# Attention product of a cosformer layer: one 32x32 tile per head instead of a shared tile per pair of heads

### What is the reference?

```python
idx = pi / 2 * arange(1, L + 1) / L
q_ = concatenate([q * sin(idx), q * cos(idx)], -1)     # per head, 16 wide -> 32 wide
k_ = concatenate([k * sin(idx), k * cos(idx)], -1)
kv = einsum('nld,nlm->ndm', k_, v)                      # 32 x 16 per head
z = 1 / maximum(einsum('nld,nd->nl', q_, k_.sum(1)), 1e-4)
attn = einsum('nld,ndm->nlm', q_, kv) * z[:, :, None]
# x = x + layernorm(attn @ Wo.T + bo), where q = relu(xn @ Wq.T + bq), k likewise, v without relu
# x = x + layernorm(ffn(layernorm(x))), ffn: 256 -> 1024 -> 1024 -> 256 with +-1 weights and relu
```

### What does the change do?

Each head gets a 32x32 weight tile of its own: 16 input rows for sine, 16 for cosine; 16 output rows for numerators and 16 for the denominator repeated. An even head's and an odd head's tile have their halves in opposite order. The product of a chunk is 16 matmuls, one for each tile, none of which accumulates on another. So that a head's q stands on both 16-row halves, ScalarE writes q to a chunk buffer, SyncE stores it twice to DRAM and loads two tensors back, and GpSimd and VectorE each multiply one of them by a combined sine and cosine table. ScalarE copies the even heads' numerators out of PSUM (`keep_even`), VectorE merges the odd ones (`merge`), gathers the denominators of all heads into one 128x512 tile in four passes (`merge`, `even_den`), inverts it once (`invert`), spreads it again with two shuffles (`spread`) and multiplies (`quotients`). The rows of Wo are reordered by the host to match. The steps stand in new places in the rounds of ScalarE and VectorE.

```diff
     by = sc.reshape(2, NB, P, T)
-    rows = np.tile(by.transpose(1, 0, 3, 2).reshape(NB, 2 * CH), (B, 1))
+    row = np.tile(by.transpose(1, 0, 3, 2).reshape(NB, 2, 1, CH), (B, 1, HD, 1)).reshape(NCH, PW, CH)
+    rows = np.tile(row, (1, P // PW, 1))
     cols = np.ascontiguousarray(by.transpose(2, 1, 3, 0)).reshape(P, NB * T * 2)
     ident = np.eye(P, dtype=np.float32)
-    r, c = np.arange(P)[:, None] % PW, np.arange(PW)[None, :]
-    mask = (r // HD == c // HD).astype(np.float32)
+    r = np.arange(P) % PW
+    mask = np.stack([r // 8 == n for n in range(4)] + [r < HD, r >= HD], axis=1).astype(np.float32)
     return rows, cols, ident, mask
+
+
+def merged_rows():
+
+    k, c, r = np.meshgrid(np.arange(KE), np.arange(P // PW), np.arange(PW), indexing="ij")
+    turn = np.where(r < HD, k, KE + k)
+    return (k * P + (c - turn) % (P // PW) * PW + r).reshape(-1)
...
-        q_all = sb("q_all", [P, KE, L])
+        q_st = sb("q_st", [P, KE, CH])
+        q_dup = sb("q_dup", [P, 2, KE, CH])
...
-        kvn = sb("kvn", [P, KE, 2, PW])
-        kvd = sb("kvd", [P, KE, 2, PW])
-
-        pos_rows = sb("pos_rows", [P, 2, CH])
+        hm = sb("hm", [P, 2, KE, PW])
+        ssb = sb("ssb", [P, KE, 2, 3 * HD])
+        ssw = sb("ssw", [P, KE, 2, 3 * HD])
+
+        pos_rows = sb("pos_rows", [P, CH])
         qsc = (sb("qsc0", [P, 2, KE, CH]), sb("qsc1", [P, 2, KE, CH]))
         att = sb("att", [P, KE, CH])
+        num_e = sb("num_e", [P, KE, CH])
+        den = sb("den", [P, CH])
+        rec = sb("rec", [P, KE, CH])
...
+        low_half, high_half = mask[:, 4:5], mask[:, 5:6]
+        q_rows = nc.dram_tensor("q_rows", [NCH, 2 * P, KE * CH], F32, kind="Internal").ap()
...
             def load_rows(c):
-                src = rows_d[bass.ds(c, 1), :].to_broadcast([P, 2 * CH])
+                src = pick(rows_d, c)
                 after(sp, s_qs, c * KE)
                 after(sp, s_qc, c * KE)
-                sp.dma_start(pos_rows[:].rearrange("p s c -> p (s c)"), src).then_inc(s_rows, 16)
+                sp.dma_start(pos_rows[:], src).then_inc(s_rows, 16)
+                rows_c = pick(q_rows, c).rearrange("(g e r) f -> e g r f", e=2, r=PW)
+                sp.wait_ge(s_qst, c * 32 + 32)
+                for e in range(2):
+                    sp.dma_start(q_dup[:, e].rearrange("p k c -> p (k c)"), rows_c[e]).then_inc(s_qd, 16)
+
+            def store_q(a):
+                rows_a = pick(q_rows, a).rearrange("(m t r) f -> t m r f", t=2, r=HD)
+                sp.wait_ge(s_q, a * KE + KE)
+                for t in range(2):
+                    sp.dma_start(rows_a[t], q_st[:].rearrange("p k c -> p (k c)")).then_inc(s_qst, 16)
...
-            def attend(c, dens=wp):
-                for s in range(2):
-                    for d in range(4):
-                        head, bank_d = ((kvn, yp[0]), (kvn, yp[1]), (kvd, dens[0]), (kvd, dens[1]))[d]
-                        h = d % 2
-                        for i in range(P // PW):
-                            rows, cols = i * PW, (i + d) % (P // PW) * PW
-                            last = nc.tensor.matmul(
-                                bank_d[cols:cols + PW, :], head[rows:rows + PW, h, s, :],
-                                qsc[side(c)][rows:rows + PW, s, h, :], start=s == 0, stop=s == 1,
-                                tile_position=(rows, cols))
+            def attend(c, odd=wp):
+
+                for d, bank_d in enumerate((yp[0], yp[1], odd[0], odd[1])):
+                    for i in range(P // PW):
+                        rows, cols = i * PW, (i + d) % (P // PW) * PW
+                        last = nc.tensor.matmul(
+                            bank_d[cols:cols + PW, :], hm[rows:rows + PW, d // 2, d % 2, :],
+                            qsc[side(c)][rows:rows + PW, d // 2, d % 2, :], start=True, stop=True,
+                            tile_position=(rows, cols))
                 last.then_inc(s_atp, 1)
...
                 layer1(f, 2)
-                pe.wait_ge(s_den, c * G + 2 * G)
+                pe.wait_ge(s_nm, c * KE + 2 * KE)
...
                 layer1(f, 7)
-                pe.wait_ge(s_att, c * KE + 2 * KE)
+                pe.wait_ge(s_den, c * G + 2 * G)
                 layer2(f, 0)
...
-            def keep_q(a, pos, banks=wp):
+            def keep_q(a, banks=wp):
                 for h in range(KE):
                     act.wait_ge(s_qp, a * KE + h + 1)
-                    nc.scalar.activation(q_all[:, h, bass.ds(pos * CH, CH)], banks[h][:], ACT.Relu,
-                                         bias=bq_col[:, h:h + 1]).then_inc(s_q, 1)
+                    if h == 0:
+                        after(act, s_qst, a * 32)
+                    nc.scalar.activation(q_st[:, h, :], banks[h][:], ACT.Relu, bias=bq_col[:, h:h + 1]).then_inc(s_q, 1)
+
+            def keep_even(c):
+                act.wait_ge(s_atp, c + 1)
+                for k in range(KE):
+                    nc.scalar.activation(num_e[:, k, :], yp[k][:], ACT.Copy, scale=low_half).then_inc(s_ne, 1)
...
                 norm(ln_o, c, ob, ob, s_on)
+                keep_even(c + 1)
                 hidden(f, 10)
-                split_att(c + 1, 0)
                 scale_v(a, 0, pos, 2)
                 scale_v(a, 1, pos, 2)
                 hidden(f, 11)
                 std(ln_2, c)
                 norm(ln_2, c, ob, x1n, s_xn2)
                 scale_v(a, 2, pos, 2)
-                split_att(c + 1, 1)
                 hidden(f, 12)
                 scale_v(a, 3, pos, 2)
                 hidden(f, 13)
@@ -921,10 +971,12 @@
                     std(ln_a, a + 1)
                     norm_x(a + 1)
                 hidden(f, 14)
-                keep_q(a, pos)
+                keep_q(a)
                 hidden(f, 15)
                 if not last:
                     split_x(a + 1)
+                split_att(c + 1, 0)
+                split_att(c + 1, 1)
...
                     sums = acc[h][:, 0:2 * VW].rearrange("p (s c) -> p s c", s=2)
-                    nc.vector.tensor_copy(k_sum[:, h, :, :], sums[:, :, PW:VW]).then_inc(s_sum, 1)
-                    nc.vector.tensor_tensor(kvn[:, h, :, :], sums[:, :, 0:PW],
-                                            mask[:].rearrange("p (o c) -> p o c", o=1).to_broadcast([P, 2, PW]),
-                                            ALU.mult).then_inc(s_kvt, 1)
-                dve.wait_ge(s_sum, (b + 1) * KE)
-                nc.vector.tensor_tensor(kvd[:].rearrange("p h s c -> p (h s) c"),
-                                        mask[:].rearrange("p (o c) -> p o c", o=1).to_broadcast([P, 2 * KE, PW]),
-                                        k_sum[:].rearrange("p h s o -> p (h s) o").to_broadcast([P, 2 * KE, PW]),
-                                        ALU.mult).then_inc(s_kvt, 1)
-
-            def q_cos(c, pos):
+                    heads = ssb[:, h].rearrange("p s (u c) -> p s u c", c=HD)
+                    nc.vector.tensor_copy(heads[:, :, 0:3:2, :], sums[:, :, 0:PW].rearrange("p s (u c) -> p s u c", c=HD)
+                                          ).then_inc(s_sum, 1)
+                    nc.vector.tensor_copy(heads[:, :, 1, :], sums[:, :, PW:VW].to_broadcast([P, 2, HD])).then_inc(s_sum, 1)
+                dve.wait_ge(s_sum, (b + 1) * 2 * KE)
+                nc.vector.stream_shuffle(ssw[:].rearrange("p h s c -> p (h s c)"), ssb[:].rearrange("p h s c -> p (h s c)"),
+                                         [(r + HD) % PW for r in range(PW)]).then_inc(s_swap, 1)
+                nc.vector.tensor_scalar(hm[:, 0], ssb[:, :, 0, 0:PW], low_half, None, ALU.mult).then_inc(s_half, 1)
+                nc.vector.tensor_scalar(hm[:, 1], ssb[:, :, 1, HD:3 * HD], high_half, None, ALU.mult).then_inc(s_half, 1)
+                dve.wait_ge(s_swap, b + 1)
+                dve.wait_ge(s_half, b * 2 + 2)
+                nc.vector.scalar_tensor_tensor(out=hm[:, 0], in0=ssw[:, :, 1, 0:PW], scalar=high_half, in1=hm[:, 0],
+                                               op0=ALU.mult, op1=ALU.add).then_inc(s_kvt, 1)
+                nc.vector.scalar_tensor_tensor(out=hm[:, 1], in0=ssw[:, :, 0, HD:3 * HD], scalar=low_half, in1=hm[:, 1],
+                                               op0=ALU.mult, op1=ALU.add).then_inc(s_kvt, 1)
+
+            def q_odd(c):
 
                 dve.wait_ge(s_rows, c * 16 + 16)
-                dve.wait_ge(s_q, c * KE + KE)
+                dve.wait_ge(s_qd, c * 32 + 32)
                 after(dve, s_atp, attended(c))
                 for h in range(KE):
-                    nc.vector.tensor_tensor(qsc[side(c)][:, 1, h, :], q_all[:, h, bass.ds(pos * CH, CH)],
-                                            pos_rows[:, 1, :], ALU.mult).then_inc(s_qc, 1)
-
-            def denominators(c, dens=wp):
+                    nc.vector.tensor_tensor(qsc[side(c)][:, 1, h, :], q_dup[:, 1, h, :], pos_rows[:], ALU.mult
+                                            ).then_inc(s_qc, 1)
+
+            def fold_den(c, n, bank_n):
+
```

(211 more changed lines are left out.)

45 lines of the change are left out of this document (21 added, 24 removed).

### Where does the old version spend its time?

How to read it: one execution, slowest core, us unless ns; L and a number is a source line. 1 busy time by engine, 2 the same in 40 slices (tenths; PEclk the granted TensorE clock), 3 DMA queues, 4 the chain that set the end, 5 groups by cost and what they waited for, 6 DMA issues and landing times.

```text
span 968.5 us, 18322 instructions
## 1 busy us (share of the span) xinstructions
PE 951.6 (98%) x6901; PEld 564.3 (58%) x6901; DVE 654.8 (68%) x1418; ACT 424.0 (44%) x844; POOL 101.1 (10%) x126
## 2 busy tenths in 40 slices
PE   8999999899999999999999999999999999999997
PEld 5878655565656556565564646464655555555544
DVE  6897888659576694847658585858585858575333
ACT  4677554534435454344434343433334343434232
POOL 1110111002020100202002020202010111101000
PEclk9999999999999999999999999999999999999999
DMA  7121111120212102121110212121212121111010
GB/s 232 62 65 55 55 44 46 66 44 1 89 22 87 22 0 87 22 65 22 47 42 21 68 28 59 35 52 41 46 43 43 43 43 43 22 44 22 1 22 22
DMA packets 16868, 45.29 MB, mean 47 GB/s; under 512 B 3521, under 2 KB 6337, under 8 KB 16833
## 3 DMA queue, kind: packets, MB, share of 16 engines
q1 hardware_dynamic: 14672, 36.95, 11.7%
q0 software_dynamic: 2160, 7.87, 5.2%
HBM read 28.56 MB, written 16.25 MB: 46 GB/s over the span
## 4 chain that ended last, share of the span: by engine, by line
PE 93%; DVE 3%; ACT 2%; DMA 1%; issue 0%; POOL 0%; ACTq 0%; SPq 0%; DVEq 0%; POOLq 0%
PE ffp L366 39%; PE wp L366 17%; PE acc L366 15%; PE yp L366 13%; PE yp L450 3%; PE acc L419 2%; PE wp L470 1%; PE wp L384 1%; DMA xa<-x 1%; DVE att L1097 1%; PE wp L450 1%; ACT ob L735 0%; DVE ln_a_stats L980 0%; ACT v_f L761 0%; DVE ln_stats L980 0%
## 5 line engine op out<-in xcount | busy, mean ns | idle before, releaser
L366 PE MATMUL ffp<-h_hi,w 128*128 128x512 f16 x704 | 267.3, 380 | 0.0
L366 PE MATMUL ffp<-h_lo,w 128*128 128x512 f16 x704 | 266.8, 379 | 0.0
L975 DVE SCALAR_TENSOR_TENSOR h_lo<-ffp,h_hi 128x512 f16<-128x512 f32 x152 | 103.2, 683 | 169.9 <-ACT h_hi L786 169.9
L786 ACT ACTIVATE h_hi<-ffp 128x512 f16<-128x512 f32 x152 | 90.3, 594 | 188.8 <-PE ffp L366 188.0
L366 PE MATMUL acc<-h_hi,w 128*128 128x512 f16 x320 | 121.4, 379 | 0.0
L366 PE MATMUL acc<-h_lo,w 128*128 128x512 f16 x320 | 121.3, 379 | 0.0
L366 PEld LDWEIGHTS ffp<-h_hi,w 128*128 128x128 f16 x704 | 68.8, 98 | 89.0 <-issue 6.2
L366 PEld LDWEIGHTS ffp<-h_lo,w 128*128 128x128 f16 x704 | 69.0, 98 | 77.1
L366 PE MATMUL yp<-w,h_hi 128*128 128x256 f16 x496 | 110.3, 273 | 0.0
L366 PE MATMUL yp<-w,h_lo 128*128 128x256 f16 x496 | 110.2, 273 | 0.0
L1097 DVE RECIPROCAL att<-att 128x512 f32<-128x512 f32 x32 | 107.2, 3351 | 0.4
(11 more groups left out here) (208 smaller groups left out, 1671.5 us busy)
## 6 DMA issues: line engine op xcount, KB each, us to landing
pos_rows<-pos_rows_in SPq DMA_DIRECT2D x16, 512.0 KB, 4.5
x1n<-x SPq DMA_DIRECT2D x16, 512.0 KB, 3.3
xa<-x SPq DMA_DIRECT2D x15, 512.0 KB, 3.3
out<-x1n SPq DMA_DIRECT2D x15, 512.0 KB, 5.1
out<-fo POOLq DMA_DIRECT2D x15, 512.0 KB, 5.3
h_hi<-k SPq DMA_DIRECT2D x2, 512.0 KB, 9.2
xa<-x SPq DMA_DIRECT2D x2, 256.0 KB, 2.9
qsc<-wkv_t SPq DMA_DIRECT2D x1, 512.0 KB, 4.7
```

The source lines that it names most:

```text
L366: return nc.tensor.matmul(dst, lhs, rhs, start=start, stop=stop)
L786: nc.scalar.activation(dst, hidden_bank(n, second)[:], ACT.Relu).then_inc(s_hh, 1)
L975: return nc.vector.scalar_tensor_tensor(out=dst, in0=src, scalar=scalar, in1=hi, op0=sign_op, op1=ALU.subtract)
```

### How fast was the old version?

| what | value |
|---|---|
| time before, median of 3 | 972.57 us (970.32 to 972.67) |
| time of the profiled execution | 970.52 us |
| its span in the trace | 968.5 us |
| PE (matmul) busy | 951.6 us, 98% |
| PEld (weight load) busy | 564.3 us, 58% |
| DVE busy | 654.8 us, 68% |
| ACT busy | 424.0 us, 44% |
| POOL busy | 101.1 us, 10% |
| share of PE in the chain that ended last | 93% |
| DMA | 45.29 MB, mean 47 GB/s |

### Did it help?

Change in run time: +1.5%.

The changed kernel takes 986.69 us (median of 4, 985.27 to 988.14) against 972.48 us of the kernel before in the same comparison: ratio 1.0154, 95% interval 1.0138 to 1.0169. It is 1.5% slower. The profiled execution took 988.14 us, its span is 986.4 us.

What follows compares the result with a forecast made beforehand. TensorE was taken to bound the kernel where the change acts (270 to 560 us). 972.6 - 13 (products) + 2 (rounds with projections), rounded down a little for the start, gave 961 us, 80% range 953 to 969.

Steps and rivals of the forecast that it cites:

- the q copies through DRAM are made chunks ahead and should stay hidden: Stores and loads of q through DRAM, made chunks ahead of use: expected to stay hidden, with no time in the sum.
- 0.9 to 1.1 us less per product: Attention product on TensorE: 16 matmuls drop one half's issue, the drain stays; thirteen chunks at 1.0 us give 13 us.
- 0.4 us lost in each of five rounds with projections: Rounds with projections: ScalarE's steps, then VectorE's merging take about 5 us against about 4.6; 2 us lost in all.
- VectorE's work changes little: VectorE: one reciprocal of 3.35 us goes; two more gathering passes and two shuffles of about 0.7 us each come.
- in its slack: ScalarE gains two copies of 0.6 us per chunk, expected to fit in its idle time.
- The feared delay from the inversion ahead of the last hidden tile: VectorE comes late, TensorE waits 1.5 us in each of thirteen rounds: about 979 us; chance of any slower result 0.09.
- counted nothing and rounded down a little: First three products, near 95 to 180 us where TensorE idles for 5: no gain counted; sum rounded down for the start.

### Why was the prediction wrong?

**The outcome.** 961 us was predicted, with 953 to 969 as range; 986.69 us was measured, against 972.48 before. The kernel was forecast to gain 11.6 us and lost 14.2: the direction was wrong.

**The step that failed: "the q copies through DRAM are made chunks ahead and should stay hidden".** The prediction put these copies, two stores and two loads of 512 KB for each chunk, at nothing. It asked only whether q arrives in time for its product, and it does. It did not ask what the copies do to the loads that share their queue. During the first batch's projections TensorE takes a chunk every 10.7 us, x has one buffer, and its next load is issued only when the last x is normalised. The changed kernel puts a pair of loads of q, 1 MB, ahead of each of two of these x loads, which then take 17.45 and 14.60 us; the same two took 3.4 and 3.2 us before. TensorE waits 23.8 us in front of the transposes of x where it waited 2.1, and the first attention product starts at 128.49 us instead of 101.99. This is the main cause, shown from three sides. Without the copies, all else changed, the kernel takes 962.38 us and the first product starts at 102.19: the copies cost 24.3 us and the rest of the change gives 8.9. The kernel before with nothing but the copies added takes 997.55 us against 971.25. And with every byte still copied but in other shapes, each store as 128 rows one behind the other and the two loads as sixteen of 16 rows, the changed kernel takes 967.3 us.

**What in the copies costs it.** Each load of q addresses DRAM as 4 blocks of 32 rows, each store as 8 blocks of 16. While the loads drain, the trace shows the DMA engines 2 to 3 tenths busy at about 103 GB/s. With nothing but 1 MB of stores in flight they are 49% busy at 131 GB/s. With loads of 128 rows one behind the other they are 93% busy at 352 GB/s, and with stores of 128 rows one behind the other, an x load and one of 256 KB beside them, 98% at 347 GB/s. That is the busy time of 4, 8 and 16 engines. The Trainium skill's page "DMA: Bandwidth & Descriptors" says, in its section "Why a DMA increments its semaphore by 16 and not by 1", that the largest number up to 16 that divides the slowest dimension of both sides is the number of engines that carry a transfer, and that on the hardware queues these are the lowest-numbered ones. The shares of this case agree with the counts; which engines they were is not shown by any run here. By the same section a load of 128 partitions, as that of x, runs on all sixteen and has landed only when the last of them is done. The trace agrees with the first half: in the kernel before, an x load that was issued alone at 63.70 us brought the DMA engines to 9 tenths (the digits 6894 in this row, 40 slices from 50 to 70 us):

```profile
DMA  0000497876884100000000000000068940000000
```

So, if the rule holds here, the x load waits for the few engines on which the loads of q stand. An estimate from this trace: the hardware queue moved 66.30 MB in 20.4% of 16 engines' 986.4 us, 20.6 GB/s for each busy engine. Two loads of q on four engines are 262 KB each, 12.7 us, where sixteen would need 3.2 us. With the 3.2 us for the two 512 KB loads of x behind them that is 16 us on the crowded engines; measured from the first issue of q at 32.36 us to the landing of x at 51.62 are 19.3 us. The next two stores, spread over eight engines, add 131 KB or 6.4 us to each, which ends at 54.6 us; the DMA engines ran at 2 to 3 tenths until about 54.

**What did not cost it.** The volume is a small part at most: with all of it in the other shapes the kernel was 4.9 us above the run without copies (967.3 to 962.38), with the 1 MB of stores per chunk alone the kernel took 963.54 us, and with 1 MB of loads of 128 contiguous rows alone 959.85. Nor was SyncE's wait for the stores: without it, but with the shapes kept, the kernel took 983.62 us. Two things stay open. In the run with other shapes the loads were also spread over 8.0 us by their sixteen issues, and loads in the old shape with no stores beside them were not run. So how the loss divides between the shape of the loads, that of the stores, and pace and volume together is not shown.

**A slower TensorE after the stall.** A part of the 26.5 us is not waiting. Granted clocks after the gaps, window, us, busy, then PEclk:

```profile
52.00:62.00 10.00, 3.65 (x72) 3.31 (x72) 8.06 (x24) 6.48 (x14) 0.00 (x0) 0.50 0.34 107
94.00:105.00 11.00, 5.18 (x79) 4.45 (x80) 10.31 (x29) 8.02 (x17) 0.50 (x1) 0.69 0.37 108
```

After 12.34 us of idling TensorE works at 0.50, the 1.2 GHz level, and the 8 transposes take 1.96 us instead of 1.04, the 64 small products behind them 1.93 instead of 1.20. That is about 1.7 us at this gap. At the second, after 7.66 us of idling, the same steps take 1.96 and 1.68 us, about 1.4 us more. Another 1.2 us are the longer preparation of the head tiles ahead of the first product, for which TensorE waits 2.03 us instead of 0.85. With the 21.7 us more of waiting these come to 26.0 of the 26.5 us.

**"0.9 to 1.1 us less per product": right in kind, the size a little small.** A product holds TensorE for 1.08 us instead of 2.28, 1.2 us less. The prediction took off the 0.88 us in which the first 16 matmuls had been issued and kept most of the other 1.40 us as second half and drain; sixteen matmuls and their drain take only 1.08. In the rounds without projections the whole 1.2 us arrives: they last 46.7 us instead of 47.9.

**"0.4 us lost in each of five rounds with projections", because TensorE waits for VectorE's merge: right in kind, too small.** ScalarE's copies take 0.67 us where 0.6 was taken, the gathering passes 0.75 where 0.7 was. TensorE waits 0.69 us for the merge, in six rounds, and the projection behind it takes 3.02 us instead of 2.76. That eats 0.95 of the 1.2 us, and these rounds go from 58.5 to 58.3 us.

**"VectorE's work changes little": held. ScalarE's copies "in its slack": only in part.** VectorE has 646.4 us of work against 654.8, although 16 reciprocals of 3.35 us are gone. ScalarE has room for its copies in total, but they stand ahead of the merge: from 200 to 600 us VectorE waits 8.3 us for them in 14 merging passes, and the chain that ends in TensorE's wait of 0.69 us at 425.85 us runs through the first of these copies. The feared delay from the inversion ahead of the last hidden tile did not come up among TensorE's waits.

**Luck in the rest of the sum.** Without the copies the change gives 8.9 us where the prediction had 11.6. From the product of chunk 3 on it gives 10.8 us there, close to the 11 that the prediction summed (13 for the products, less 2 at the merge), but only because two errors cancel: more per product, and more lost at the merge. Up to that product it loses 1.8 us, where the prediction counted nothing and rounded down a little.

### What carries over to other kernels?

A transfer that is "early enough" can still be on the critical path through what is queued behind it: list the loads that share its queue, and for each how little time it has between its buffer coming free and its use. Read the DMA share while a new transfer drains: here 2 to 5 tenths with work still queued went with outermost dimensions of 4 and 8, and 9 tenths with 128. So where the share is low with work queued, look at the outermost dimension of both sides first. The section "Rules for kernel authors" of the Trainium skill's page "DMA: Bandwidth & Descriptors" advises a multiple of 16 there, ideally the 128 partitions; here the same bytes in such shapes gave back 19.4 of the 24.3 us that the copies cost.

### What did the runs show of the hardware?

- Two stores of 512 KB each that wrote 8 blocks of 16 rows had landed 11.1 us after the issue of the second; written as 128 rows one behind the other they had landed after 5.0 us, 4 KB a row in both.
- A DMA issue of 64 KB takes SyncE about half a microsecond (16 in 8.01 us), so sixteen of them moved their 1 MB no faster than 131 GB/s.
- A shuffle of 128x512 float32 on VectorE takes 731 ns, a gathering pass from PSUM with a scalar for each partition 742 to 747 ns, and the plain clamp of half the partitions before took 689 ns.
- Thirty-two 32x32 matmuls of 512 columns hold TensorE for 2.28 us and sixteen for 1.08 us: the time halves with the count, though the second half with its drain had taken 1.40 us of the 2.28.
